# Routing of the first layer from x laid out by inputs, the quantised weight in PSUM, and a signal per gathered tile

### What does this kernel compute?

```python
def ffn(x):   # 2048 tokens x 256, 32 experts
    logits = einsum('bsd,ed->bse', x, router_w)
    probs = softmax(logits)
    top1_w, top1_idx = max(probs), argmax(probs)
    w_q = clip(round(weight / 0.5), -1, 1) * scale[:, None]
    for e in range(32):   # a token takes its own expert alone
        y = einsum('bsi,oi->bso', x, w_q * expert_masks[e])
        out = where(top1_idx == e, y * top1_w, out)
    return out
# gate, value, query and output products around a decaying sum along the sequence (DECAY 0.95)
def memory(x): ...
x = x + 0.5 * ffn(layernorm(x))
x = x + memory(layernorm(x))
x = x + 0.5 * ffn(layernorm(x))
```

### Which lines change?

The host also passes x laid out by inputs (x_T). In the first layer the logits come straight from it, with a router whose mean over the inputs is taken off, by expert first and then transposed by token; they are scaled by the inverse deviation later, for the softmax alone. Statistics of groups 1 to 3 come after all groups are routed. The quantised weight is copied to PSUM and read there by the builds, and 24 experts instead of 16 are built ahead. The loads at the start are in another order. The last store of results of a layer goes in two halves, and each gathered tile has a semaphore of its own instead of one for two.

```diff
-AHEAD = 16
+AHEAD = 24
...
+        xT = ring[:, :, :].rearrange("p t d -> p (t d)").rearrange("p (g k t) -> p g k t", g=GROUPS, k=KC)
...
+        r_mid = sb("r_mid", [P, KC, E])
+        lgT = sb("lgT", [E, 2, GT])
...
+        W_Q, R_SUM = PJ[0], RT[:, 0:E]
...
-                sp.wait_ge(y_out, PAIRS * L + HALF * (c + 1))
-                sp.dma_start(ys_tiles[:, c * CHUNK:(c + 1) * CHUNK, :],
-                             ys[:, b * CHUNK:(b + 1) * CHUNK, :]).then_inc(y_sent[b], 16)
+                parts = 2 if c == CHUNKS - 1 else 1
+                n = CHUNK // parts
+                for h in range(parts):
+                    sp.wait_ge(y_out, PAIRS * L + HALF * c + n // 2 * (h + 1))
+                    sp.dma_start(ys_tiles[:, c * CHUNK + h * n:c * CHUNK + (h + 1) * n, :],
+                                 ys[:, b * CHUNK + h * n:b * CHUNK + (h + 1) * n, :]).then_inc(y_sent[b], 16)
...
+            sp.dma_start(rT[:, :, :], router_T).then_inc(r_in, 16)
+            for g in range(GROUPS):
+                sp.dma_start(xT[:, g], x_T[:, g]).then_inc(xT_in[g], 16)
             load_x(0)
-            sp.dma_start(rT[:, :, :], router_T).then_inc(r_in, 16)
-            load_x(1)
             sp.dma_start(w_nat[:, :, :], weight_T).then_inc(w_in, 16)
-            sp.dma_start(bias_in[:, :], bias).then_inc(b_in, 16)
             sp.wait_ge(fill_done, 1)
...
                 sp.dma_start(xs_fill[:, c], w_mask[:, E - CHUNK:E].rearrange("p e k d -> p (e k d)")).then_inc(filled, 16)
-                if c < 2:
-                    load_x(2 + c)
+            for g in range(1, GROUPS):
+                load_x(g)
+            sp.dma_start(bias_in[:, :], bias).then_inc(b_in, 16)
             sp.dma_start(scale_b[:, :], scale.partition_broadcast(P)).then_inc(scale_in, 16)
-            for c in range(CHUNKS - 2):
+            for c in range(CHUNKS - 1):
                 load_masks(c)
+            sp.wait_ge(filled, 16 * FILLS)
+            load_masks(CHUNKS - 1)
             sp.wait_ge(scattered, 16 * TILES)
...
             load_rows(0, 1)
-            sp.wait_ge(filled, 16 * FILLS)
-            load_masks(CHUNKS - 2)
-            load_masks(CHUNKS - 1)
             sp.dma_start(w_raw, att_w).then_inc(att_in, 16)
...
-            def take(g):
-                for t in range(g * J, (g + 1) * J):
-                    take_tile(t, taken[t // 2])
+            def take(first, end):
+                for t in range(first, end):
+                    take_tile(t, taken[t])
...
-                    pool.wait_ge(y_sent[b], sent(L, CHUNKS // 2))
+                    pool.wait_ge(y_sent[b], sent(L, b, CHUNKS // 2 + b))
...
-            take(0)
-            take(1)
+            take(0, 7)
...
-            take(2)
+            take(7, 12)
...
-            take(3)
+            take(12, TILES)
...
+            def copy_logits_T(g):
+                act.wait_ge(xt_full, g + 1)
+                if g > 1:
+                    act.wait_ge(lg_ready, g - 1)
+                act.copy(lgT[:, g % 2, :], XT[g % 2][0:E, :]).then_inc(xt_out, 1)
+            copy_logits_T(0)
+            copy_logits_T(1)
+            act.wait_ge(quant_done, 1)
+            act.copy(W_Q[:, :], w_qT[:, :, :].rearrange("p k o -> p (k o)")).then_inc(w_q_done, 1)
...
-            normalise_ffn(0, 1)
-            copy_T_ffn(0, 0)
-            normalise_ffn(0, 2)
-            copy_T_ffn(0, 1)
-            normalise_ffn(0, 3)
-            copy_T_ffn(0, 2)
-            copy_T_ffn(0, 3)
+            copy_logits_T(2)
+            copy_logits_T(3)
+            for g in range(1, GROUPS):
+                normalise_ffn(0, g)
...
+            def scale_logits():
+                dve.wait_ge(ln["F"]["rstd"], GROUPS)
+                dve.wait_ge(lg_read, (J + 1) * GROUPS)
+                dve.tensor_tensor(lm[:, :, :], lm[:, :, :], rstd[:, 0:GROUPS, :].rearrange("p g j -> p (g j)").unsqueeze(2)
+                                  .to_broadcast([P, TILES, E]), ALU.mult).then_inc(lm_scaled, 1)
...
-                                  w_qT[:, :, :].rearrange("p k o -> p (k o)").unsqueeze(1).to_broadcast([P, 2, KC * D]),
-                                  ALU.mult).then_inc(w_ready, 1)
+                                  W_Q[:, :].unsqueeze(1).to_broadcast([P, 2, KC * D]), ALU.mult).then_inc(w_ready, 1)
...
-            def add_ffn(L, g, done):
+            def add_ffn(L, t, done):
...
-                for j in range(J):
-                    t = g * J + j
-                    if j % 2 == 0:
-                        dve.wait_ge(taken[t // 2], 2 * 16 * (L + 1))
-                    dve.scalar_tensor_tensor(out=xt[:, t, :], in0=yt[:, t, :], scalar=half_w[:, t:t + 1],
-                                             in1=xt[:, t, :], op0=ALU.mult, op1=ALU.add).then_inc(done, 1)
-            def add_and_norm_mem(g):
-                add_ffn(0, g, x1_done)
-                dve.wait_ge(x1_done, J * (g + 1))
-                norm_stats("A", g, 2 * GROUPS + g, g)
+                dve.wait_ge(taken[t], 16 * (L + 1))
+                dve.scalar_tensor_tensor(out=xt[:, t, :], in0=yt[:, t, :], scalar=half_w[:, t:t + 1],
+                                         in1=xt[:, t, :], op0=ALU.mult, op1=ALU.add).then_inc(done, 1)
+            def add_and_norm_mem(g, first=0):
+                s, n, q = ln["A"], g, 2 * GROUPS + g
+                for j in range(J + 1):
+                    if first <= j < J:
+                        add_ffn(0, g * J + j, x1_done)
+                    if j > 0:
+                        dve.wait_ge(x1_done, g * J + j)
+                        dve.bn_stats(stats[:, q, j - 1, :], xt[:, g * J + j - 1, :]).then_inc(s["stats"], 1)
+                norm_sums("A", n, q)
...
-            for g in range(GROUPS):
-                dve.wait_ge(x_in[g], 16)
-                norm_stats("F", g, g, g)
-                if g > 0:
-                    norm_bias("F", g - 1, g - 1)
+            dve.wait_ge(r_summed, 1)
+            dve.scalar_tensor_tensor(out=r_mid[:, :, :], in0=R_SUM.unsqueeze(1).to_broadcast([P, KC, E]), scalar=-1.0 / D,
+                                     in1=rT[:, :, :], op0=ALU.mult, op1=ALU.add).then_inc(r_mid_done, 1)
             dve.wait_ge(w_in, 16)
             dve.tensor_scalar(w_qT[:, :, :], w_nat[:, :, :], -THRESH / 2, None, ALU.is_lt).then_inc(low_done, 1)
-            norm_bias("F", GROUPS - 1, GROUPS - 1)
             dve.wait_ge(low_done, 1)
...
                                      op0=ALU.is_gt, op1=ALU.subtract).then_inc(quant_done, 1)
-            dve.wait_ge(b_in, 16)
-            dve.tensor_scalar(half_b[:, :], bias_in[:, :], 0.5, None, ALU.mult).then_inc(bias_ready, 1)
             dve.wait_ge(consts_done, 3)
...
                 number(0, g)
-            dve.wait_ge(quant_done, 1)
+                if g == 0:
+                    dve.wait_ge(x_in[g], 16)
+                    norm_stats("F", g, g, g)
+                if g == 1:
+                    norm_bias("F", 0, 0)
+            for g in range(1, GROUPS):
+                dve.wait_ge(x_in[g], 16)
+                norm_stats("F", g, g, g)
+                if g > 1:
+                    norm_bias("F", g - 1, g - 1)
+            norm_bias("F", GROUPS - 1, GROUPS - 1)
+            scale_logits()
+            dve.wait_ge(b_in, 16)
+            dve.tensor_scalar(half_b[:, :], bias_in[:, :], 0.5, None, ALU.mult).then_inc(bias_ready, 1)
+            dve.wait_ge(w_q_done, 1)
             for u in range(AHEAD // 2):
...
-            add_ffn(0, 1, x1_done)
+            for j in range(2):
+                add_ffn(0, J + j, x1_done)
...
-            dve.wait_ge(x1_done, 2 * J)
-            norm_stats("A", 1, 2 * GROUPS + 1, 1)
+            add_and_norm_mem(1, first=2)
...
+            def router_sum():
+                pe.wait_ge(r_in, 16)
+                pe.wait_ge(ones_f_done, 1)
+                for k in range(KC):
+                    ins = pe.matmul(R_SUM, ones_f[:, :], rT[:, k, :], start=(k == 0), stop=(k == KC - 1))
+                ins.then_inc(r_summed, 1)
+            def logits_by_expert(g):
+                pe.wait_ge(xT_in[g], 16)
+                if g > 1:
+                    pe.wait_ge(xt_out, g - 1)
+                for k in range(KC):
+                    ins = pe.matmul(XT[g % 2][0:E, :], r_mid[:, k, :], xT[:, g, k, :], start=(k == 0), stop=(k == KC - 1))
+                ins.then_inc(xt_full, 1)
+            def logits_by_token(g):
+                pe.wait_ge(xt_out, g + 1)
+                if g > 1:
+                    pe.wait_ge(lg_read, (J + 1) * (g - 1))
+                for j in range(J):
+                    ins = pe.transpose(LG[0][g][:, j * E:(j + 1) * E], lgT[:, g % 2, j * P:(j + 1) * P], ident[0:E, 0:E])
+                ins.then_inc(lg_ready, 1)
...
             pe.wait_ge(ident_done, 1)
-            transpose_ffn(0, 0)
-            pe.wait_ge(r_in, 16)
-            logits(0, 0)
-            transpose_ffn(0, 1)
+            router_sum()
+            pe.wait_ge(r_mid_done, 1)
```

(60 more changed lines are left out.)

### What does the profiler show before the change?

How to read it: one execution, slowest core, us unless ns; L and a number is a source line. 1 busy time by engine, 2 the same in 40 slices (tenths; PEclk the granted TensorE clock), 3 DMA queues, 4 the chain that set the end, 5 groups by cost and what they waited for, 6 DMA issues and landing times. The chain is left out here.

```text
span 272.0 us, 3046 instructions
## 1 busy us (share of the span) xinstructions
PE 157.4 (58%) x970; PEld 137.9 (51%) x970; DVE 165.1 (61%) x417; ACT 90.5 (33%) x151; POOL 91.8 (34%) x93
## 2 busy tenths in 40 slices
PE   0349991068777500399899999588407887730000
PEld 0149980058667400288688878586306786620000
DVE  6454549529996636688998989573503746631322
ACT  1374293045732210455648453414001322200000
POOL 2232767400000047882305055517620000006771
PEclk9999999999999955579999999895555979985555
DMA  6999972199688413230000001002235568742664
GB/s 182 410 422 380 422 292 80 60 411 374 199 241 280 158 49 104 80 83 13 2 0 0 4 0 59 19 2 98 78 113 176 168 201 251 234 154 67 204 194 153
DMA packets 26722, 43.64 MB, mean 160 GB/s; under 512 B 2256, under 2 KB 22864, under 8 KB 25040
## 3 DMA queue, kind: packets, MB, share of 16 engines
q1 hardware_dynamic: 23632, 35.03, 36.8%
q0 software_dynamic: 3072, 8.39, 9.8%
HBM read 24.55 MB, written 18.87 MB: 160 GB/s over the span
## 5 line engine op out<-in xcount | busy, mean ns | idle before, releaser
L331 POOL DMA_INDIRECT ring<-results_by_expert,row x32 | 33.0, 1030 | 102.2 <-issue 102.2
L327 POOL DMA_INDIRECT rows_by_expert<-xf,row x32 | 34.9, 1091 | 23.7 <-issue 14.3
L897 PE MATMUL XT<-ident,ring 128*128 128x128 f32 x128 | 23.4, 318 | 33.1 <-DMA ring<-rows_by_expert 21.9
L910 PE MATMUL O<-w_exp,load_hi 128*128 128x256 f32 x128 | 38.4, 329 | 4.4 <-DVE load_lo L659 4.1
L464 ACT CAST load_hi<-XT 128x512 fp32r<-128x512 f32 x32 | 18.8, 586 | 66.5 <-PE XT L897 66.5
L659 DVE TENSOR_TENSOR load_lo<-XT,load_hi 128x512 fp32r<-128x512 f32 x32 | 22.0, 688 | 30.7 <-ACT load_hi L464 30.1
L897 PEld LDWEIGHTS XT<-ident,ring 128*128 128x128 f32 x128 | 17.3, 163 | 34.9 <-DMA ring<-rows_by_expert 23.6
L910 PE MATMUL O<-w_exp,load_lo 128*128 128x256 f32 x128 | 34.7, 301 | 0.0
L690 DVE SCALAR_TENSOR_TENSOR xt<-ring,half_w,xt 128x256 f32<-128x256 f32 x32 | 16.0, 546 | 28.3 <-DMA ring<-results_by_expert,row 28.3
L910 PEld LDWEIGHTS O<-w_exp,load_hi 128*128 128x128 f32 x128 | 27.3, 213 | 8.7 <-DVE load_lo L659 8.7
L910 PEld LDWEIGHTS O<-w_exp,load_lo 128*128 128x128 f32 x128 | 27.2, 213 | 0.0
(11 more groups left out here) (110 smaller groups left out, 306.9 us busy)
## 6 DMA issues: line engine op xcount, KB each, us to landing
w_mask<-in_masks_T SPq DMA_DIRECT2D x8, 1024.0 KB, 17.6
ring<-rows_by_expert SPq DMA_DIRECT2D x16, 512.0 KB, 4.8
results_by_expert<-ring SPq DMA_DIRECT2D x16, 512.0 KB, 3.2
rows_by_expert<-w_mask SPq DMA_DIRECT2D x4, 1024.0 KB, 11.2
xt<-in_x SPq DMA_DIRECT2D x4, 512.0 KB, 7.4
out_x<-xt SPq DMA_DIRECT2D x8, 256.0 KB, 2.4
work<-in_att_w SPq DMA_DIRECT2D x1, 1024.0 KB, 10.8
rows_by_expert<-xf,row POOLq DMA_INDIRECT x32, 2.6
```

The lines of the kernel that those rows point to most:

```text
L327: pool.indirect_dma_start(xs_dram, bass.IndirectOffsetOnAxis(ap=row[:, t:t + 1], axis=0), xf[:, t, :], None, bounds_check=LAST_ROW, oob_is ...
L331: pool.indirect_dma_start(yt[:, t, :], None, ys_dram, bass.IndirectOffsetOnAxis(ap=row[:, t:t + 1], axis=0), bounds_check=LAST_ROW, oob_is ...
L897: ins = pe.transpose(XT[b][:, at:at + P], xs[:, 2 * m + s, k * P:(k + 1) * P], ident[:, :])
L910: ins = pe.matmul(O[b][:, s * D:(s + 1) * D], part[:, b, (s * KC + k) * P:(s * KC + k + 1) * P], w_exp[:, 2 * q + s, k, :], start=(k == 0 ...
```

### How long did it take before?

| | |
|---|---|
| median of 3 runs | 272.74 us (272.72 to 274.79) |
| profiled execution | 273.77 us, its span 272.0 us |
| busy: PE, DVE | 157.4 us (58%), 165.1 us (61%) |
| busy: ACT, POOL | 90.5 us (33%), 91.8 us (34%) |
| moved by DMA | 43.64 MB, mean 160 GB/s |
| mean granted TensorE clock | 0.839 of full speed |

### What was expected?

Bound at the start by a VectorE and GpSimd chain of routing, 16 scatters, then expert row loads. Rows 7.5 us later against 7.4 given back leave the time hardly moved: 273.0 us, range 267 to 279.

### Did it help?

New time over old: 1.0177, so slower.

The changed kernel takes 278.41 us (median of 4 runs, 276.48 to 279.01) against 272.83 us for the kernel before on the same chip (4 runs, 272.72 to 274.79): a ratio of 1.0177, 95% interval 1.0119 to 1.0235. It is slower. The profiled execution took 278.18 us, its span 276.4 us.

The account below looks back on a forecast made before the run.

Parts of the forecast that it names:

- the late first scatter: Before the experts: GpSimd finishes all four inverse deviations first, the last near 38 us, where the first scatter starts instead of 25.4.
- the start: Up to the request for the experts' rows: sixteen scatters take 20.4 us, rows asked for near 60, 7.5 us later.
- four builds of 1.21 us leave the expert loop, worth about 3: In the expert loop, where VectorE was taken as full: four builds fewer give back about 3 us.
- The gains behind the loop: After the expert loop: half-size last stores, an earlier first bias of the memory layer and 0.4 at the end, 4.4 us.
- The first bias of the memory layer: At 111.44 us before: comes some 2 us earlier, as one gather and three statistics fewer precede it.
- The halved last stores: At the end of each layer: half-size last stores of results give back about 1 us per layer.
- One signal per gathered tile: At the end of the kernel: a gain of 0.4 us.
- The forecast's way to slower: At the scatters: builds reading PSUM still stretch those beside them, six by 1 us each, and the kernel takes 279 us.

### Why was the prediction right in part and wrong in its sum?

**The main cause.** The change made the kernel slower because it moved the statistics of three groups behind all routing, while GpSimd's program still finished all four inverse deviations before its first scatter. The first scatter went from 25.36 to 39.41 us, the last one ended at 60.29 instead of 50.90, and the experts' rows, which wait for all sixteen, were asked for 9.4 us later. This is shown twice: putting only the first group's four scatters ahead of the other deviations brought the ratio to the kernel before from 1.0177 to 0.9991; putting each group's statistics back behind its own routing, with the scatters between the deviations, brought it to 0.9886.

**Right: the late first scatter was foreseen, with its cause; the figure was partly luck.** The forecast put the last deviation near 38 us, and it began at 38.20. But the terms it gave for this (the weight there at 12.48, quantising 1.1, routing 14, statistics 7.7, a wait for TensorE 1.5) add up to 36.8. Measured, quantising began at 12.17, routing took 13.2 and the statistics 7.4, while VectorE waited 4.4 us for TensorE's logits (1.32 and 3.10). The longer wait has a cause of the same kind as the late scatters: ScalarE's program normalises the first group's rows, until 25.1 us, before it copies the third group's logits, which TensorE had ready at 19.1. Copying them first wasn't tried.

**Mis-sized: the start, 7.5 us forecast, 9.4 measured.** The forecast let the first scatter begin near 38; the last deviation itself takes 1.0 us on GpSimd, and the scatter began at 39.41. Sixteen scatters took 20.9 us and not 20.4.

**Wrong: "four builds of 1.21 us leave the expert loop, worth about 3".** The loop, from the first to the last scaled pair, took 31.5 us before and 31.8 after; with the four builds put back into it the time stayed the same (ratio 1.0175 against 1.0177). With builds the loop is held by VectorE, at 2.33 us a pair in the profile. Without them, by the waits in the trace, it is held by the row loads: each is issued behind the store of an earlier chunk and feeds TensorE 4.7 us later, and two pairs take 3.85 us, 1.93 a pair. So a build taken out gives back 0.4 us at best, 1.6 for the four. The one load that took 5.9 us instead of 4.7 ate that. The variant with the four builds put back had such a late load too, and its loop took 32.2 us, so against it the four gave 0.4 in all. No variant changed the loads themselves. Reading VectorE as full told which engine to relieve, and not how soon the next limit stands behind it; yet VectorE's timeline of the kernel before shows that limit, in the pairs behind its last build:

```profile
...
81.70 0.69 DVE L667 TENSOR_TENSOR ring<-O,scale_b 128x512 f32<-128x512 f32 x1
...
85.63 0.68 DVE L667 TENSOR_TENSOR ring<-O,scale_b 128x512 f32<-128x512 f32 x1
...
89.61 0.68 DVE L667 TENSOR_TENSOR ring<-O,scale_b 128x512 f32<-128x512 f32 x1
...
```

These are every second pair: 3.9 to 4.0 us for two, 1.98 a pair.

**The gains behind the loop: 4.4 us forecast, 5.3 measured, one of them not there.** The first bias of the memory layer was to come 2 us nearer; from the last scaled pair to the bias 2.8 us came back (9.7 late, then 7.0). The halved last stores were to give 1 per layer. In the first layer they gave nothing: the first gather started 0.8 us sooner behind the last scaled pair, but while VectorE ran an operation that reads two operands from SBUF, and it ended 0.9 us after that operation in both kernels. The second gather starts 7.65 us after the last scaled pair in both. This looks like the slowing of the scatters beside builds that read SBUF; moving that operation wasn't tried. The timelines before and after:

```profile
...
96.53 2.29 DVE L771 TENSOR_TENSOR w_lo<-work,w_hi 128x2048 fp32r<-128x2048 f32 x1 [2.02 <-ACT w_hi L514]
98.24 1.51 POOL L331 DMA_INDIRECT ring<-results_by_expert,row  x1 [47.34 <-issue]
...
```

```profile
...
106.28 2.29 DVE L809 TENSOR_TENSOR w_lo<-work,w_hi 128x2048 fp32r<-128x2048 f32 x1 [2.02 <-ACT w_hi L533]
107.20 2.29 POOL L342 DMA_INDIRECT ring<-results_by_expert,row  x1 [46.91 <-issue]
...
```

In the second layer 2.7 us came back between the last scatter and the first gather. Of these 0.8 lie behind the last scaled pair, where the halved store acts. The rest lies in the loop there; the whole stretch took between 44.1 and 45.8 us in the changed kernel and its four variants, so no more than a part of it belongs to the change. One signal per gathered tile gave 0.1 at the end and not 0.4.

**Right: the builds spared the scatters.** The forecast's way to slower was that builds that read PSUM would still stretch the scatters. They didn't: all scatters beside the builds took 0.97 us. With the weight read from SBUF again five took 1.97, and the last one ended 4.7 us later. So this part of the change is worth having: without it the kernel took 2.6 us more by the ratios, whose intervals overlap.

Together: 1.9 us too little for the start, 3.3 for the loop (0.3 later instead of 3 earlier) and 0.7 in small terms (1.0 for the first layer's store, 0.2 in the memory layer and 0.3 at the end, less 0.8 at the bias), less the 1.7 that the second layer gave beyond the forecast, make 4.2; the forecast's own sum was 7.5 - 7.4 = 0.1, and the span grew by 4.4. The medians differ by 5.6; the runs of the changed kernel spread over 2.5, its profiled run among the middle ones, so the last us is not assigned. The measured time lies within the range that was given, 267 to 279, but near its upper end by luck: the forecast came to 279 by six scatters stretched by 1 us each, which did not happen, and the time came there by the start and the loop.

**Left open.** Why one row load of the first expert loop is late in the changed kernel and all four variants (TensorE waited for it 1.75 to 2.24 us, in the kernel before never more than 1.01 once the loop ran) wasn't tried. One thing in the traces goes with it: in each of the five a 16 KB packet of instructions, which took 0.9 to 1.6 us, is moved by DMA while that load is under way (in the changed kernel at 90.74 us). In the kernel before one comes at 71.16, during a load that took 5.3 us instead of 4.7 while VectorE still held the loop, and the next at 88.96, when all rows were there. But in the second layer some such packets come during loads that are on time, so it is not shown to be the cause. Loading the weight ahead of x by inputs wasn't tried either: VectorE waited 8.1 us for it, but the first logits by token came only at about 12.2, so about 1 us was to be had.

### What carries over to other kernels?

An engine's program is a queue: when the inputs of an early entry are moved later, everything behind it moves too, however long its own inputs have been ready. After reordering one engine, go through the programs of the engines it feeds and put each step where its inputs now arrive; here giving GpSimd's steps and VectorE's statistics such an order was worth 7.9 us and turned 1.8% slower into 1.1% faster. And before work is taken out of a loop because one engine is full, look for a stretch of the same loop where that engine is not: its pace there bounds the gain. Here the kernel before had one, at 1.98 us a pair against 2.33 with builds, so that taking out a build could not give back its 1.21 us but only about 0.35.

### What did the runs show of the hardware?

Indirect DMA on GpSimd slows beside VectorE operations that read both operands from SBUF, and not beside the same operations with one operand in PSUM: scatters then follow each other every 2.27 us against 1.28. VectorE lost nothing by it, as twelve builds took 13.72 us beside the slowed scatters and 13.66 beside the others. The stretched pitch is that of two builds (2 x 1.14 us). The Trainium skill, "SBUF — State Buffer", section "SBUF: two separate sides", says that VectorE with two SBUF inputs and a GpSimd operation that reads SBUF take one port pair as an exclusive lock for a whole instruction, the other blocking. On GpSimd's side these traces agree: 1.97 us with both operands in SBUF, 0.97 with one in PSUM, for scatters whose row numbers lie in SBUF. That VectorE is blocked in turn is not seen here.

After the late row load of the changed kernel TensorE had stood idle for 1.75 us, and its granted clock was 0.53 of 2.4 GHz from 96 to 98 us, near the level of 1.2 GHz; matmuls of 128x256 then followed each other every 0.21 us instead of 0.12. After such waits of 2.19 us (four builds put back) and 2.12 us (weight read from SBUF) it stayed at 1.00. A wait in this loop can thus be paid for a little longer than it lasts.
